# A gated cross-attention and mixture-of-experts block: row statistics, normed rows and turned keys moved from the prelude into the first batch

## The chip, the cores and the metric

The kernel runs on one core of a Trainium2 chip. The metric is device time in microseconds, of one execution. TensorE (PE) multiplies and transposes, VectorE (DVE) and ScalarE (ACT) do elementwise work and empty PSUM, GpSimd (POOL) does elementwise work and issues the indirect DMAs, SyncE (SP) issues most of the plain DMAs.

## The reference

Sixteen sequences of 128 rows, 256 wide (`x`), and a context of 16 x 128 x 64. A layer norm, a latent cross-attention with 16 heads whose gated result is added to `x`, a second layer norm, and a mixture of 64 experts (top 6 of each row, at most 384 rows an expert) with a shared SwiGLU, gated and added:

```
x = x + tanh(g_xattn) * attention(layernorm(x), ctx)
x = x + tanh(g_ffn)   * experts(layernorm(x))

q_big  = (layernorm(x) @ Wq.T) * w_kc_q     # per head
kv     = ctx * cos + rotate_half(ctx) * sin
scores = (q_big * W_qr) . (kv * W_kr)
out    = softmax(scores) @ kv, times w_kc_kv, times Wo
```

The four query-side weights are multiplied together once into one matrix, `WA`, which takes a normed row straight to what is multiplied with `kv`; `w_kc_kv` and `Wo` likewise into `WO`.

## The kernel before

There are four parts. The **prelude** (about 0 to 40 us) makes `WA` and loads and prepares the rows. The **attention** part then goes through the 16 batches (L740 on: `step(c)`), with each batch's second layer norm, routing and scatter trailing it by some steps. Then come the shared SwiGLU and the expert loop, and at the end the rows are gathered and stored. The change touches the prelude and step 0 alone.

Each engine runs its own list in program order and waits at semaphores, so the order of the work is what is written in the engine's block. Rows are handled in four quarters g of four batches.

Prelude, by engine:

- **SP** issues loads in this order (L318 to L331): quarter 0 of `x`, the first half of the head weights (`load_heads(0)`, four DMAs into `w_qr0`, `w_q0`, `w_qr1`, `w_q1`), `w_kr`, `load_heads(1)`, quarter 1, half of `w_q`, quarter 2, the other half, quarter 3, then gate, `w_kv`, `w_o` and the shared weights, and the zeroing of the slot buffer. **ACT** issues the constants, the gates and `ctx_in` (L505 to L507).
- **DVE**: `statistics(g)` (L1005 to L1014: four bn_stats, four bn_aggr, one small tensor_scalar `veps`), `normal_rows(g)` (L1016 to L1019: four tensor_scalar of 128x256 from SBUF to SBUF), `keys_leave(g)` (L1023: `kvT_all` from PSUM), `query_weights(r)` (L1027: half of `WA` from PSUM).
- **POOL**: `inverse_roots(g)` (L388, a power of -1/2 on 128x4) behind each `statistics(g)`; the three products of the rotation (L396 to L398: `rope1`, and two halves of `rope2`, which lies in `cT`); their sum twice into `kv2` (L402) and once into `kv` (L405); later the splitting of the shared weights into two rounded parts (L415, L417).
- **PE**: `fuse_keys(r)` (L660, L662), `fuse_both(r)` (L669), `fuse_query(r)` (L679), `turn_query(r)` (L689) make `WA` in two halves r; `turn_rows1(g)` (L694, eight transposes) turns a quarter's normed rows, `turn_keys(g)` (L694, four transposes) turns a quarter of the keys.
- **ACT** empties PSUM behind these: `t1T`, `t2`, `aT`, half of `WA`, and `rows_turned(g)` (L530, two copies into `xnT_all`).

Step 0 of the attention, by engine. PE: `queries(0)` (L739), `scores(0, 0)` and `scores(0, 1)` (L756), `queries(1)`, `turn_probs` (L762), `context` (L775), `scores(1, 0)`, then once `fuse_out` (L731), whose eight products DVE rounds in `output_weights` (L1045, L1047). DVE: `maxima` (L1059), `normalise` (L1083, L1086: a reciprocal and a tensor_tensor of 128x1024, both inputs in SBUF). ACT: 16 `exps` (L557), then the copies of `qT` and of the turned probabilities.

PE enters the attention part only when all rows are turned:

```
            pe.wait_ge(wa_ready, 4)
            pe.wait_ge(tr_ready, 2 * B // 4)
            pe.wait_ge(ld["gate"], 16)
            queries(0)
            scores(0, 0)
```

and the normed rows of all quarters lie in the two softmax buffers, which are free until the first `exps`:

```
        xn_all = [probs, probsT]
        xn_of = lambda b: xn_all[b // 8][:, (b % 8) // 4, (b % 4) * D:(b % 4 + 1) * D]
        keys_ps = lambda g: (A, SC[0])[g // 2][:, (g % 2) * SG:(g % 2 + 1) * SG]
```

## Time and profile before

| what | value |
|---|---|
| median of 3 runs | 687.67 us (685.12 to 693.08) |
| the profiled execution: its own time | 686.13 us |
| its span in the profile | 684.3 us |
| mean granted clock of TensorE | 0.972 of full speed |
| busy: PE, DVE, ACT, POOL | 613.7, 446.8, 335.8, 361.8 us |

The span is what the profiler sees from the first instruction to the last; 1.8 us of the execution's own time lie outside it. A median of three runs stands 1.5 us above the profiled execution, and the runs are 8 us apart from first to last. In the timelines an instruction has a start and a duration in us; "idle before" is how long its engine stood still before it, and behind the arrow is what ended that wait. Starts of neighbours overlap a little, since engines take up the next instruction before the last one has drained.

### The profile page before, as it was taken

To read this page: it belongs to the slowest core of one execution; us is meant where nothing else is said; L and a number is where in the kernel's file an instruction comes from. 1 tells how busy PE (TensorE), PEld (TensorE's weight loads), DVE (VectorE), ACT (ScalarE), POOL (GpSimd) and SP (SyncE) were. 2 spreads that over 40 slices of the span, in tenths; PEclk is the share of its full clock that TensorE was granted. 3 is DMA by queue.
4 is the path that set the end of the run, shared out by engine and by line. 5 is a ranking of instruction groups with operands and counts; after the bars stand their busy time and mean duration, and the time that the engine had idled before them with its cause. 6 is when DMAs were issued, how large, how long until landed. Compare 5 with 4: busy or idle time off the path is not lost.

```text
span 684.3 us, 12900 instructions
## 1 busy us (share of the span) xinstructions
PE 613.7 (90%) x4156; PEld 492.8 (72%) x4156; DVE 446.8 (65%) x1200; ACT 335.8 (49%) x1005; POOL 361.8 (53%) x315
## 2 busy tenths in 40 slices
PE   2787999999999998999899999999999998999900
PEld 1673888778887886778787777878787776778700
DVE  2746578888888888874565665565666565456407
ACT  1255577777776777442144443444554443344400
POOL 4640112665566645774036666657666666575750
PEclk9999999999999999999999999999999999999965
DMA  9999999312111211223669999999999999899769
GB/s 279 420 365 356 350 365 375 119 69 68 51 50 67 76 59 51 84 106 121 204 177 251 285 281 239 249 258 268 297 287 293 291 251 261 208 253 292 123 96 326
DMA packets 93889, 147.48 MB, mean 216 GB/s; under 512 B 9104, under 2 KB 67824, under 8 KB 93424
## 3 DMA queue, kind: packets, MB, share of 16 engines
q1 hardware_dynamic: 66448, 111.73, 49.2%
q0 software_dynamic: 23472, 30.65, 23.4%
q10 hardware_dynamic: 3888, 4.04, 1.7%
q8 instruction: 49, 0.80, 0.5%
q14 instruction: 32, 0.26, 0.1%
HBM read 81.73 MB, written 64.65 MB: 214 GB/s over the span
## 4 chain that ended last, share of the span: by engine, by line
PE 63%; DMA 15%; issue 8%; DVE 6%; POOL 4%; ACT 2%; SPq 1%; POOLq 1%; DVEq 0%; ACTq 0%
PE SC L934 14%; DMA y<-yo_all,home 12%; PE A L739 8%; PE bank L787 6%; PE A L963 5%; PE SC L756 5%; PE A L775 5%; PE A L967 4%; PE bank L855 3%; PE SC L762 3%; PE SC L877 3%; PE A L892 3%; POOL y L477 2%; DMA x_all<-x 2%; PE bank L814 1%
## 5 line engine op out<-in xcount | busy, mean ns | idle before, releaser
L477 POOL DMA_INDIRECT y<-yo_all,home x131 | 202.1, 1543 | 142.2 <-DVE home L1211 45.1
L934 PE MATMUL SC<-xnT_all,w_o 128*128 128x256 f32 (+5 forms) x876 | 168.2, 343 | 0.0
L934 PEld LDWEIGHTS SC<-xnT_all,w_o 128*128 128x128 f32 (+1 forms) x876 | 142.1, 187 | 10.4 <-issue 0.7
L628 ACT ACTIVATE yo_all<-A,chosen 128x256 f32<-128x256 f32 x192 | 77.1, 472 | 90.8 <-PE A L967 67.8
L439 POOL DMA_INDIRECT xbuf<-xrow,slot_row x96 | 96.4, 1004 | 27.3 <-issue 26.7
L1259 DVE TENSOR_TENSOR kvT_all<-xnT_all,SC 128x384 f32<-128x384 f32 x64 | 35.5, 554 | 98.4 <-PE SC L934 89.9
L557 ACT ACTIVATE probs<-SC,negmax 128x128 f32<-128x128 f32 x256 | 89.8, 417 | 8.2 <-DVE negmax L1059 8.2
L963 PE MATMUL A<-w_o,kvT_all 128*128 128x256 f32 x274 | 72.4, 384 | 5.4 <-ACT yo_all L628 5.4
L1197 DVE COPY xnT_all<-bank 128x384 f32<-128x384 f32 x128 | 65.4, 553 | 15.7 <-PE bank L855 14.2
L557 ACT ACTIVATION_READ_ACCUMULATOR probs<-SC,negmax 128x1 f32 x256 | 65.9, 258 | 0.0
L421 POOL TENSOR_SCALAR veps<-mv 128x1 f32<-128x1 f32 x16 | 3.7, 234 | 108.3 <-DVE mv L1070 108.3
L963 PEld LDWEIGHTS A<-w_o,kvT_all 128*128 128x128 f32 x274 | 50.1, 190 | 14.9 <-issue 6.6
L638 ACT ACTIVATE xnT_all<-SC 48x384 f32<-48x384 f32 x64 | 31.0, 484 | 60.5 <-PE SC L934 60.5
L739 PE MATMUL A<-xnT_all,fused 128*128 128x128 f32 x512 | 59.9, 275 | 0.8 <-DVE fused L1027 0.8
L739 PEld LDWEIGHTS A<-xnT_all,fused 128*128 128x128 f32 x512 | 58.5, 192 | 1.1 <-DVE fused L1027 1.0
L967 PE MATMUL A<-t,qT 64*128 64x256 f32 x274 | 51.4, 429 | 0.0
L1059 DVE TENSOR_REDUCE negmax<-SC 128x8 f32<-128x1024 f32 x32 | 38.9, 1218 | 16.3 <-PE SC L756 16.2
L635 ACT ACTIVATE xnT_all<-SC 128x384 f32<-128x384 f32 x64 | 31.5, 492 | 32.9 <-PE SC L934 32.4
L855 PE MATMUL bank<-cst,fused 128*128 128x128 f32 x274 | 44.6, 289 | 1.7 <-issue 1.7
L855 PEld LDWEIGHTS bank<-cst,fused 128*128 128x128 f32 x274 | 29.5, 143 | 22.4 <-issue 22.3
L756 PEld LDWEIGHTS SC<-kvT_all,qT 64*128 64x128 f32 x512 | 31.0, 187 | 18.0 <-issue 15.3
L1086 DVE TENSOR_TENSOR probs<-probs,rsum 128x1024 f32<-128x1024 f32 x32 | 39.2, 1225 | 1.1
(160 smaller groups left out, 991.6 us busy)
## 6 DMA issues: line engine op xcount, KB each, us to landing
w_o<-ew SPq DMA_DIRECT2D x64, 496.0 KB
xbuf<-empty SPq DMA_DIRECT2D x4, 6576.0 KB, 49.3
fused<-xbuf SPq DMA_DIRECT2D x64, 411.0 KB, 6.0
t<-ew SPq DMA_DIRECT2D x128, 48.0 KB
y<-zrow SPq DMA_DIRECT2D x2, 2432.0 KB, 30.6
y<-yo_all,home POOLq DMA_INDIRECT x131
x_all<-x SPq DMA_DIRECT2D x4, 512.0 KB, 12.9
w_q<-wq SPq DMA_DIRECT2D x2, 1024.0 KB, 14.7
```

The source lines that it names most:

```text
L439: pool.indirect_dma_start(xbuf, bass.IndirectOffsetOnAxis(ap=slot_row[:, b % NX, k:k + 1], axis=0), xrow[:, b % NX, :], None, bounds_check ...
L477: pool.indirect_dma_start(y2[e % 2], bass.IndirectOffsetOnAxis(ap=home[:, e % NS, j:j + 1], axis=0), yo[e % 4][:, j, :], None, compute_op= ...
L557: ins = act.activation(probs[:, g, n * P:(n + 1) * P], SC[g][:, n * P:(n + 1) * P], ACT.Exp, bias=negmax[:, q, h:h + 1], accum_out=sums[:, ...
L628: ins = act.activation(yo[e % 4][:, j, :], yps(j), ACT.Copy, scale=chosen[:, e % NS, 0, j:j + 1])
L739: mm = pe.matmul(A[:, a * P:(a + 1) * P], WA[:, d, a * P:(a + 1) * P], xnT_all[:, d, b * P:(b + 1) * P], start=(d == 0), stop=(d == DCH - 1))
L756: mm = pe.matmul(SC[g][:, head(a, r)], qT[rows, g * HH // 2 + a, :], kvT_all[rows, b * P:(b + 1) * P], start=True, stop=True)
L787: mm = pe.matmul(out_ps, cT_parts[x][:, a, :], WO_parts[k][:, a, :], start=((k, x, a) == (0, 0, 0)), stop=((k, x, a) == (*PARTS[-1], HC - 1)))
L855: tile = lambda d, j: pe.transpose(xt_ps[d][:, j * P:(j + 1) * P], X[e % 4][:, j, d * P:(d + 1) * P], ident)
L934: mm = pe.matmul(ps[:, lo:hi], w[:, d, a:b], XT[e % 2][:, d, lo:hi], start=(d == 0), stop=(d == DCH - 1))
L963: pe.matmul(yps(j), h0[q][:, j * P:(j + 1) * P], w_e[e % 4][:, DCH * GUW:EW], start=True, stop=False)
L967: return pe.matmul(yps(j), h1[q][half, at:at + P], w_e2[e % 4][half, :], start=False, stop=True)
L1197: dve.tensor_copy(XT[e % 2][:, d, :], xt_ps[d]).then_inc(xt_ready, 1)
```

## The change

The first batch needs only quarter 0 of the normed rows. The change loads quarter 0 of `x` behind the head weights, and the other three behind `w_q`; it moves the load of `ctx_in` from ACT's queue to SP's, behind quarter 0. On PE, quarter 1 is turned behind the keys, which themselves move behind `queries(0)`, quarters 2 and 3 in step 0. Statistics and norming on DVE, the inverse roots on POOL and the copies on ACT move with them. The normed rows have four buffers now, in `probs`, `w_kr` and `w_q1`, and the turned keys leave through the same two PSUM banks as the rows. The wait for the gate's weights moves behind `fuse_out`.

```diff
-        xn_all = [probs, probsT]
+        xn_parts = [nc.alloc_sbuf_tensor_at(f"xn{g}", [P, B // 4, D], F32, offset=sbuf_at[place] + skip)
+                    for g, (place, skip) in enumerate((("probs", 0), ("w_kr", 0), ("w_q1", 0), ("w_q1", B // 4 * D * 4)))]
...
-        keys_ps = lambda g: (A, SC[0])[g // 2][:, (g % 2) * SG:(g % 2 + 1) * SG]
+        keys_ps = lambda g: rows_ps[g % 2]
...
-            load_rows(0)
             load_heads(0)
             sp.dma_start(w_kr[:, :, :], wkr).then_inc(ld["kr"], 16)
             load_heads(1)
-            load_rows(1)
+            load_rows(0)
+            sp.dma_start(ctx_raw, ctx_in).then_inc(ld["ctx"], 16)
             load_queries(0)
-            load_rows(2)
             load_queries(1)
-            load_rows(3)
+            for g in range(1, 4):
+                load_rows(g)
...
-            inverse_roots(1)
             pool.wait_ge(rope_step, 3)
...
-            inverse_roots(2)
-            inverse_roots(3)
+            for g in range(1, 4):
+                inverse_roots(g)
             pool.tensor_tensor(kv[:, :, :], rope1[:, :, :], rope2, ALU.add).then_inc(rope_step, 1)
...
-            act.dma_start(ctx_raw, ctx_in).then_inc(ld["ctx"], 16)
...
             second_product(0)
+            second_product(1)
             rows_turned(0)
-            second_product(1)
-            rows_turned(1)
             third_product(0)
-            rows_turned(2)
             query_weights(0)
             third_product(1)
-            rows_turned(3)
             query_weights(1)
...
+            act.wait_ge(rope_step, 3)
             queries(0)
...
+                if c == 0:
+                    rows_turned(2)
                 if there(c):
                     probs_leave(c, 0)
                     probs_leave(c, 1)
+                if c == 0:
+                    rows_turned(3)
...
+            rows_turned(1)
             exps(0, 0)
...
             def turn_keys(g):
                 pe.wait_ge(kv2_ready, 2)
-                pe.wait_ge(*((t1_ready, 2) if g < 2 else (t2_ready, 2)))
+                pe.wait_ge(tr_ready, g % 2 + 1)
+                wait(pe, kt_ready, g - 1)
...
             pe.wait_ge(wa_ready, 4)
-            pe.wait_ge(tr_ready, 2 * B // 4)
-            pe.wait_ge(ld["gate"], 16)
+            pe.wait_ge(tr_ready, 2)
             queries(0)
+            for g in range(4):
+                turn_keys(g)
+            turn_rows1(1)
             scores(0, 0)
...
                 if there(c + 1):
                     queries(c + 1)
+                if c == 0:
+                    turn_rows1(2)
...
                     context(c, 1)
                 if c == 0:
+                    turn_rows1(3)
+                    pe.wait_ge(tr_ready, 8)
                     fuse_out()
                     pe.wait_ge(wo_ready, HP)
+                    pe.wait_ge(ld["gate"], 16)
...
             statistics(0)
+            normal_rows(0)
+            query_weights(0)
+            query_weights(1)
             statistics(1)
-            normal_rows(0)
-            statistics(2)
-            normal_rows(1)
-            statistics(3)
-            normal_rows(2)
             for g in range(B // 4):
                 keys_leave(g)
-            normal_rows(3)
-            query_weights(0)
-            query_weights(1)
+            normal_rows(1)
+            statistics(2)
...
                     maxima(c, 1)
+                if c == 0:
+                    normal_rows(2)
+                    statistics(3)
+                if there(c):
                     normalise(c, 0)
...
                     normalise(c, 1)
+                if c == 0:
+                    normal_rows(3)
```

On GpSimd, from the inverse roots of quarter 0 on, before (`rstd` is an inverse root, `rope` and `cT` the rotation's products, the two `kv` of 128x16x64 are `kv2`):

```order
L388 TENSOR_TENSOR rstd<-veps,mhalf 128x4 [waits var_ready,rstd_ready]
L396 TENSOR_TENSOR rope<-qT,cst 128x1024 [waits ld_const,ld_ctx]
L397 TENSOR_TENSOR cT<-qT,cst 128x16x32
L398 TENSOR_TENSOR cT<-qT,cst 128x16x32
L388 TENSOR_TENSOR rstd<-veps,mhalf 128x4 [waits var_ready]
L402 TENSOR_TENSOR kv<-rope,cT 128x16x64 [waits rope_step]
L402 TENSOR_TENSOR kv<-rope,cT 128x16x64
L388 TENSOR_TENSOR rstd<-veps,mhalf 128x4 [waits var_ready] x2
L405 TENSOR_TENSOR kv<-rope,cT 128x1024
```

and after the change:

```order
L389 TENSOR_TENSOR rstd<-veps,mhalf 128x4 [waits var_ready,rstd_ready]
L397 TENSOR_TENSOR rope<-qT,cst 128x1024 [waits ld_const,ld_ctx]
L398 TENSOR_TENSOR cT<-qT,cst 128x16x32
L399 TENSOR_TENSOR cT<-qT,cst 128x16x32
L402 TENSOR_TENSOR kv<-rope,cT 128x16x64 [waits rope_step]
L402 TENSOR_TENSOR kv<-rope,cT 128x16x64
L389 TENSOR_TENSOR rstd<-veps,mhalf 128x4 [waits var_ready] x3
L405 TENSOR_TENSOR kv<-rope,cT 128x1024
```

The five rotation and `kv2` products now stand in one run behind the first inverse root, and `kv` waits for the last three inverse roots.

On VectorE, from the small tensor_scalar of quarter 0's statistics on, after the change (`xn_50` is quarter 0 of the normed rows, `xn_51` quarter 1, `fused` holds `WA`):

```order
L1018 TENSOR_SCALAR veps<-mv 128x4 [waits ln_step]
L1025 TENSOR_SCALAR xn_50<-x_all,mv,rstd 128x256 [waits rstd_ready]
L1025 TENSOR_SCALAR xn_50<-x_all,mv,rstd 128x256 x3
L1033 COPY fused<-A 128x512 [waits wa_done]
L1033 COPY fused<-SC 128x512 [waits wa_done]
L1012 BN_STATS stats<-x_all 128x6 [waits ld_x1]
L1012 BN_STATS stats<-x_all 128x6 x3
L1015 BN_AGGR mv<-stats 128x2 [waits ln_step] x4
L1018 TENSOR_SCALAR veps<-mv 128x4 [waits ln_step]
L1029 COPY kvT_all<-bank 128x512 [waits kt_done] x4
L1025 TENSOR_SCALAR xn_51<-x_all,mv,rstd 128x256 [waits t2_done,rstd_ready]
L1025 TENSOR_SCALAR xn_51<-x_all,mv,rstd 128x256 x3
```

Before, the statistics of quarter 1 stood between the statistics and the norming of quarter 0, and the copies into `fused` were the last of the prelude:

```order
L1014 TENSOR_SCALAR veps<-mv 128x4 [waits ln_step]
L1008 BN_STATS stats<-x_all 128x6 [waits ld_x1]
L1008 BN_STATS stats<-x_all 128x6 x3
L1011 BN_AGGR mv<-stats 128x2 [waits ln_step] x4
L1014 TENSOR_SCALAR veps<-mv 128x4 [waits ln_step]
L1019 TENSOR_SCALAR probs<-x_all,mv,rstd 128x256 [waits rstd_ready]
L1019 TENSOR_SCALAR probs<-x_all,mv,rstd 128x256 x3
```

Now the norming of quarter 0 follows directly on the inverse root that GpSimd makes of its statistics.

On TensorE, between `queries(0)` and the first scores, before:

```order
L689 MATMUL SC<-cst,aT 128x128 x7
L739 MATMUL A<-xnT_all,fused 128x128 [waits ld_gate,tr_ready,wa_ready]
L739 MATMUL A<-xnT_all,fused 128x128 x15
L756 MATMUL SC<-kvT_all,qT 128x128 [waits kt_ready,qT_ready]
L756 MATMUL SC<-kvT_all,qT 128x128 x15
```

and after, from the last of the four groups of key transposes on, all of which stand behind `queries(0)` (`kv` is `kv2` here, `bank` one of two PSUM banks):

```order
L692 MATMUL bank<-cst,kv 128x128 [waits kt_ready,tr_ready,kv2_ready]
L692 MATMUL bank<-cst,kv 128x128 x3
L692 MATMUL bank<-cst,xn_51 128x128 [waits tr_ready,kt_ready,xn_ready]
L692 MATMUL bank<-cst,xn_51 128x128 x3
L692 MATMUL bank<-cst,xn_51 128x128 [waits tr_ready]
L692 MATMUL bank<-cst,xn_51 128x128 x3
L751 MATMUL SC<-kvT_all,qT 128x128 [waits kt_ready,qT_ready]
L751 MATMUL SC<-kvT_all,qT 128x128 x15
L734 MATMUL A<-xnT_all,fused 128x128 x16
```

Four groups of key transposes and the eight transposes of quarter 1 stand between `queries(0)` and the scores now, with waits for the copies and the norming on VectorE in between.

## Rows read from the trace of the kernel before

**Rows 1.** The chain of waits from 0 to 75 us: start us, us, what.

```profile
7.81 14.09 DMA x_all<-x
...
23.65 2.35 DVE veps L1014
25.99 1.29 DVE probs L1019 x4
```

**Rows 2.** Windows: stretch and length, busy us (instructions) by engine, clock, DMA share, GB/s.

```profile
5.00:10.00 5.00, 0.00 (x0) 0.00 (x0) 1.85 (x9) 0.20 (x1) 1.05 (x1) 1.00 1.03 330
...
55.00:60.00 5.00, 4.89 (x30) 2.87 (x32) 0.07 (x2) 1.39 (x2) 0.00 (x0) 0.66 1.06 372
...
140.00:155.00 15.00, 14.98 (x132) 12.59 (x131) 13.12 (x32) 11.41 (x47) 9.19 (x11) 1.00 0.19 68
```

**Rows 3.** Timeline of PE: start us, us, line, out<-in, count [idle before <-releaser].

```profile
11.90 0.70 PE L660 MATMUL A<-w_q,w_qr 128*64 128x128 f32 x4 [11.90 <-DMA w_q<-wkcq]
...
17.27 0.69 PE L660 MATMUL A<-w_q,w_qr 128*64 128x128 f32 x4 [1.69 <-DMA w_q<-wkcq]
...
27.33 1.42 PE L694 MATMUL bank<-cst,probs 128*128 128x128 f32 x8 [3.42 <-DVE probs L1019]
...
35.51 1.95 PE L679 MATMUL SC<-w_q,t 128*64 128x256 f32 x16
...
38.57 1.09 PE L689 MATMUL SC<-cst,aT 128*128 128x128 f32 x8
40.45 3.84 PE L739 MATMUL A<-xnT_all,fused 128*128 128x128 f32 x32 [0.78 <-DVE fused L1027]
45.39 2.06 PE L756 MATMUL SC<-kvT_all,qT 64*128 64x128 f32 x32 [1.10 <-ACT qT L547]
...
55.11 1.86 PE L762 MATMUL SC<-cst,probs 128*128 128x128 f32 x8 [1.70 <-DVE probs L1086]
```

**Rows 4.** Timeline of POOL.

```profile
7.49 1.05 POOL L388 TENSOR_TENSOR rstd<-veps,mhalf 128x4 f32<-128x4 f32 x1 [5.88 <-DVE veps L1014]
10.73 2.35 POOL L396 TENSOR_TENSOR rope<-qT,cst 128x1024 f32<-128x1024 f32 x1 [2.19 <-DMA qT<-ctx_in]
...
14.25 1.26 POOL L398 TENSOR_TENSOR cT<-qT,cst 128x512 f32<-128x512 f32 x1
...
21.30 4.66 POOL L402 TENSOR_TENSOR kv<-rope,cT 128x1024 f32<-128x1024 f32 x2
...
35.91 1.36 POOL L415 CAST w_sgu_high<-w_sgu 128x1408 fp32r<-128x1408 f32 x1 [3.34 <-DMA w_sd<-shd]
37.35 3.18 POOL L417 TENSOR_TENSOR w_sgu_low<-w_sgu,w_sgu_high 128x1408 fp32r<-128x1408 f32 x1
...
273.66 0.73 POOL L429 TENSOR_TENSOR x_low<-x2T,x_high 128x256 fp32r<-128x256 f32 x1
```

**Rows 5.** Timeline of DVE, its row at 35.93 from a narrow window.

```profile
5.45 1.41 DVE L1008 BATCH_NORM_STATS2 stats<-x_all 128x6 f32<-128x256 f32 x4 [1.00 <-DMA x_all<-x]
...
18.26 1.40 DVE L1008 BATCH_NORM_STATS2 stats<-x_all 128x6 f32<-128x256 f32 x4 [10.92 <-DMA x_all<-x]
...
32.56 1.29 DVE L1023 COPY kvT_all<-A 128x512 f32<-128x512 f32 x2 [2.21 <-PE A L694]
...
35.93 1.48 DVE L1019 TENSOR_SCALAR probsT<-x_all,mv,rstd 128x256 f32<-128x256 f32 x1
...
50.79 0.20 DVE L1083 RECIPROCAL rsum<-sums 128x8 f32<-128x8 f32 x1 [1.84 <-ACT probs L557]
...
53.59 0.20 DVE L1083 RECIPROCAL rsum<-sums 128x8 f32<-128x8 f32 x1 [1.33 <-ACT probs L557]
...
273.71 0.77 DVE L1128 TENSOR_TENSOR cum<-cum,mask 128x64 f32<-128x64 f32 x1
```

**Rows 6.** Timeline of ACT.

```profile
31.98 1.01 ACT L521 COPY aT<-SC 128x1024 f32<-128x1024 f32 x1 [2.61 <-PE SC L679]
```

**Rows 7.** One line of DVE: durations in ns (min/median/max), first and last start.

```profile
L1128 DVE TENSOR_TENSOR cum<-cum,mask x16: 193/317/768, 105.0 to 304.2; 128x64 f32<-128x64 f32 x16
```

More of the change, by code:

```diff
@@ L183, in program @@
         aT = nc.alloc_sbuf_tensor_at("aT", [P, HP, D], F32, offset=sbuf_at["w_q1"])
-        xn_all = [probs, probsT]
-        xn_of = lambda b: xn_all[b // 8][:, (b % 8) // 4, (b % 4) * D:(b % 4 + 1) * D]
+        xn_parts = [nc.alloc_sbuf_tensor_at(f"xn{g}", [P, B // 4, D], F32, offset=sbuf_at[place] + skip)
+                    for g, (place, skip) in enumerate((("probs", 0), ("w_kr", 0), ("w_q1", 0), ("w_q1", B // 4 * D * 4)))]
+        xn_of = lambda b: xn_parts[b // 4][:, b % 4, :]
         ctx_raw = qT[:, :, :].rearrange("p a b -> p (a b)").rearrange("p (b c) -> p b c", c=DC)
@@ L674, in fuse_query @@
                 pe.wait_ge(t2_ready, r + 1)
-                if r:
-                    pe.wait_ge(kt_ready, 4)
                 for n in half(r):
@@ L683, in turn_query @@
                 pe.wait_ge(at_ready, r + 1)
-                if r == 0:
-                    pe.wait_ge(kt_ready, 2)
                 for n in half(r):
@@ L698, in turn_rows1 @@
                 pe.wait_ge(xn_ready, 4 * g + 4)
+                wait(pe, kt_ready, 4 * (g > 0))
                 for d in range(DCH):
@@ L710, in _ @@
             fuse_both(0)
+            fuse_both(1)
             pe.wait_ge(ld["const"], 32)
             turn_rows1(0)
-            fuse_both(1)
-            turn_rows1(1)
             fuse_query(0)
-            for g in range(B // 4):
-                turn_keys(g)
-            turn_rows1(2)
             turn_query(0)
             fuse_query(1)
-            turn_rows1(3)
             turn_query(1)
@@ L827, in step @@
                     project(c - 1)
+                if (c + 1) % 4 == 0 and c + 1 < B:
+                    pe.wait_ge(tr_ready, 2 * (c + 1) // 4 + 2)
                 if there(c + 1):
                     queries(c + 1)
+                if c == 0:
+                    turn_rows1(2)
                 if there(c):
@@ L1017, in normal_rows @@
                 dve.wait_ge(rstd_ready, g + 2)
+                if g:
+                    dve.wait_ge(*((t2_done, 2) if g == 1 else (wa_done, 2)))
                 for b in range(4 * g, 4 * g + 4):
```

## The prediction

> **What bounds the kernel now.** I read the windows first, to see which part a change at the front can reach. From about 70 us on, TensorE is the bound: in the window 140 to 155 it is busy for 14.98 of 15 us [rows 2]. What the change gains or loses before that moves everything behind it by the same amount, so the question is only when `fuse_out` and the first scores of step 1 start.
>
> Then the chain of waits for the first 75 us. Its longest piece is a transfer of `x` issued at 7.81 that takes 14.09 us: quarter 2, which lands at 21.90. Behind it come quarter 2's statistics, a `veps` of 2.35 us, and the norming of quarter 1 [rows 1]. Only then, at 27.33, does TensorE go on, after 3.42 us of standing still, and the query weights stand behind that in its list [rows 3]. So rows that the first batch does not need hold up `WA`. That is the wait which the change takes away.
>
> The `veps` row is the second thing to see. It is a tensor_scalar on 128x4, and takes 2.35 us. It starts at 23.65; GpSimd's two `kv2` additions, 4.66 us together, start at 21.30 and end at 25.96, and `veps` ends at 26.00 [rows 1, 4]. The same happens to the last norming instruction at 35.93: 1.48 us, where four of them together take 1.29 elsewhere, beside a GpSimd cast that runs from 35.91 to 37.27 [rows 1, 4, 5]. A tensor_scalar from SBUF to SBUF that meets a running GpSimd instruction waits until that instruction ends. It also holds for a tensor_tensor with both inputs in SBUF: the one at 273.71 takes 0.77 us for 64 columns, where its line's shortest takes 0.19, beside a GpSimd subtraction that ends at 274.39 [rows 4, 5, 7].
>
> **Loads.** By the window from 5 to 10 us the queues move 330 GB/s [rows 2]. The head weights no longer stand behind quarter 0 (512 KB) and no longer share with `ctx_in` (512 KB): 1,024 KB at 330 GB/s is 3.1 us, so TensorE starts at 8.75 where it was 11.90. The second half of the head weights comes 5.37 us later (11.90 to 17.27), so 14.1. Quarter 0 follows as quarter 1 did, 1.0 us behind (17.27 to 18.26): 15.1 [rows 3, 5]. `ctx_in`, of the same size, lands about 16.4, with something for the switch between transfers. The halves of `w_q` come next, about 2.5 us each at this rate, and are in time for what uses them.
>
> **Norming of quarter 0.** From quarter 0's statistics (5.45) to the end of its inverse root (7.49 + 1.05) it was 3.1 us, so the root ends at 18.2 [rows 4, 5]. TensorE has fused the keys by about 20 and waits for the normed rows. On GpSimd nothing now separates that root from the rotation's products, since `ctx_in` is there by then. GpSimd takes up the first product as its root ends, before the root's semaphore has reached VectorE. The four norming instructions then meet five GpSimd products in a row: from 10.73 to 15.51 the three of the rotation took 4.78 us, and a `kv2` addition takes 2.33 [rows 4].
>
> How the two engines take turns there no row shows; the ends are these. If the norming never has to wait, it is done at 18.3 + 1.3 = 19.6. If it waits for all five products, at 18.2 + 4.78 + 4.66 + 1.4 = 29.0. I take turns in strict alternation, since the cast of rows 4 got in between the third and the fourth norming instruction, which stood ready behind one another: so each of the four waits for one product. That is 4.78 + 2.33 + 0.6 for the norming itself, and the norming ends at 25.9.
>
> The Trainium skill (SBUF — State Buffer, "Who interferes with whom") says that VectorE and GpSimd share a pair of SBUF ports as an exclusive lock, that the loser blocks for the whole instruction, and that issue order decides who blocks. The rows at 23.65 and 35.93 agree; no row tests a run of instructions on both sides.
>
> **To the first scores.** From 27.33 (turned rows) to 31.98, when ACT takes up the product of `fuse_query(0)`, it was 4.65 us, with TensorE at half clock after its idle time (1.42 us for eight transposes, 1.09 at full clock) [rows 3, 6]. Now TensorE starts these rows at 25.95, after six us of idle, so 30.6. The copy takes 1.01; `turn_query(0)` 1.09; `fuse_query(1)` 1.95; another copy 1.01; `turn_query(1)` 1.09; the copies into `WA` 0.78 [rows 3, 6]. The keys and rows that filled these gaps before have left, so it is a plain sum: `queries(0)` starts at 37.55 where it was 40.45. That is 2.9 us won.
>
> It is given back at once. Behind `queries(0)` (3.84, to 41.4) come the keys: 0.7 until VectorE has the first of them, four copies at 0.6 each (1.29 for two) [rows 5], then quarter 1's norming (1.3), then its eight transposes (1.09). The scores stand behind these in TensorE's list and start at 47.0; before, they started 1.1 us behind `queries(0)`, at 45.39 [rows 3]. So +1.6 us. TensorE stands still for 2.3 us there. After 1.70 us of idle at 55.11 eight transposes took 1.86, and the granted clock of 55 to 60 is 0.66; after 1.69 us at 17.27 nothing slowed [rows 2, 3]. Half clock would cost 0.4 on the transposes and 0.8 on the scores. As rows fall both ways, I take half of it, 0.6, between 0 and 1.2. Together **+2.2 us**.
>
> **Step 0.** VectorE gets the norming of quarter 2 (1.3) and the statistics of quarter 3 (1.9) before `normalise(0, 0)`. It waited there 1.84 us for the exponentials, and 1.33 before the second half [rows 5]: 3.2 us of cover for 3.2 of work, cost 0. Without the cover it would be up to 3.2. The eight transposes of quarter 2 lie in a gap of TensorE. Those of quarter 3 stand before `fuse_out`, which also waits until ACT has copied them out: 1.09 and about 0.6, estimated from ACT's 1.01 for twice the width [rows 3, 6]: **+1.7 us**, since every instruction there waits for the one before.
>
> The last part is GpSimd again. `kv` now waits for the inverse root of quarter 3, whose statistics end as `normalise(0, 0)` starts. Root (1.05) and `kv` (2.33) then lie beside the two `normalise`, each with two SBUF inputs. Either `kv` runs first and the second `normalise` waits about 2.1 us for it, as at 273.71 [rows 4, 5], or it waits itself, `context` comes 0.6 later, and the norming of quarter 3 is caught in turn by the weight splits behind `kv` (1.36 and 3.18 us [rows 4]); that again costs about two. Bounds 0 and 3.2 (one split in full); I take **+2.1 us**.
>
> The sum is 2.2 + 1.7 + 2.1 = 6.0 us on the profiled execution's 686.13: **692.1 us**. The median of the runs shown is 687.67, 1.5 above that execution, so against the median it is 4.4 us, or 0.6%.
>
> **The rivals.**
>
> *The norming goes through unhindered.* If `ctx_in` lands after the inverse root, GpSimd waits for it and the four norming instructions run in their 1.3 us. Then TensorE goes on at 19.7 without a long idle, at full clock, and `fuse_query(0)` ends at 22.7 instead of 30.6: 7.9 us sooner, 692.1 - 7.9 = 684.2 us, faster than before. It decides from the point where `ctx_in` comes later than 18.2. For it: before, on ACT's queue, it landed only at 10.73, five us after quarter 0 [rows 4, 5]. Against it: only 1.0 to 1.3 us of data lie between quarter 0 and it, and 3.1 us of work.
>
> *One wait only.* The norming waits for the first product (2.35) and then runs its four instructions together, ending at 21.9, 4.0 us before 25.9: 686.4 to 688.1, by the clock that TensorE then has.
>
> *GpSimd keeps its turn.* A waiting VectorE instruction is not served between two GpSimd instructions that stand ready. `veps` at 23.65 may be such a case, since the first `kv2` addition had just ended when it came; the cast at 35.91 says only that GpSimd gets its turn. Then the norming waits for all five products and ends at 29.0: 3.1 us more, 695.2 us, slower by 1.1%.
>
> *The change does not do what it says.* If quarter 0 lands no earlier than quarter 2 did, or step 0 hides its added work wholly while the first scores come as before, the time stays near 686.
>
> **How the numbers follow.** Alternation 0.50 (its own range 689 to 695); one wait 0.15; unhindered 0.13; GpSimd keeps its turn 0.17; no effect 0.05. The 1% that a measurement of this kernel can tell from no change is 6.9 us about 687.67. Above 694.5 lie most of the third-named rival's 0.17 and a tenth or so of alternation: 0.22. Below 680.8 none of the cases lies by its sum; without the 2.1 and the 0.6 the unhindered one comes to 681.5, so 0.05. The rest, 0.73, is within 1%. The range runs from 683, just under the unhindered case, to 696.5, above the case where GpSimd keeps its turn.
>
> **What would show it.** TensorE's first matmul near 8.75 and the second half near 14.1. The four norming instructions of quarter 0: alternation makes each of the first three wait 1 to 2.4 us, one wait makes only the first long, and unhindered shows 1.3 us together. `queries(0)` near 37.5, the first scores near 47 and not right behind it; one of the two `normalise`, or `kv`, longer than alone; `fuse_out` about 6 us later than before. I am wrong if the norming ends before 22, if the scores start before 45.4, or if TensorE's time per step behind 80 us changes.

## The result: 691.62 us, and the profile after

The changed kernel takes 691.62 us in the median of 20 runs (688.53 to 699.10), the kernel before 686.76 in 20 runs beside them (683.68 to 693.58). The ratio is 1.006, with a 95% interval from 1.0035 to 1.0084: 0.6% slower, within the 1% that the prediction named as what can be told from no change, and still a loss. Ratios and their intervals leave out slow executions, which are over 1.5% above the fastest of the same kernel, and medians do not, so a ratio need not be that of the two medians. The profiled execution takes 689.92 us with a span of 688.1, where before had 686.13 and 684.3. The mean granted clock is 0.968 of full speed, where it was 0.972.

GpSimd's timeline of the changed kernel, first the rotation, then step 0; it answers to [rows 4]:

```profile
17.19 1.05 POOL L389 TENSOR_TENSOR rstd<-veps,mhalf 128x4 f32<-128x4 f32 x1 [15.58 <-DVE veps L1018]
18.23 2.33 POOL L397 TENSOR_TENSOR rope<-qT,cst 128x1024 f32<-128x1024 f32 x1
20.53 1.29 POOL L398 TENSOR_TENSOR cT<-qT,cst 128x512 f32<-128x512 f32 x1
21.79 1.30 POOL L399 TENSOR_TENSOR cT<-qT,cst 128x512 f32<-128x512 f32 x1
23.16 4.69 POOL L402 TENSOR_TENSOR kv<-rope,cT 128x1024 f32<-128x1024 f32 x2
...
56.06 2.52 POOL L405 TENSOR_TENSOR kv<-rope,cT 128x1024 f32<-128x1024 f32 x1
58.52 2.35 POOL L415 CAST w_sgu_high<-w_sgu 128x1408 fp32r<-128x1408 f32 x1
60.96 3.16 POOL L417 TENSOR_TENSOR w_sgu_low<-w_sgu,w_sgu_high 128x1408 fp32r<-128x1408 f32 x1
```

VectorE's timeline of the changed kernel, which answers to [rows 5]:

```profile
18.28 7.37 DVE L1025 TENSOR_SCALAR xn<-x_all,mv,rstd 128x256 f32<-128x256 f32 x4 [1.24 <-POOL rstd L389]
...
44.40 1.37 DVE L1025 TENSOR_SCALAR xn<-x_all,mv,rstd 128x256 f32<-128x256 f32 x4
...
49.56 2.36 DVE L1062 TENSOR_REDUCE negmax<-SC 128x8 f32<-128x1024 f32 x2 [1.99 <-PE SC L751]
...
55.14 1.23 DVE L1089 TENSOR_TENSOR probs<-probs,rsum 128x1024 f32<-128x1024 f32 x1
...
56.78 2.88 DVE L1089 TENSOR_TENSOR probs<-probs,rsum 128x1024 f32<-128x1024 f32 x1
59.59 6.70 DVE L1025 TENSOR_SCALAR xn<-x_all,mv,rstd 128x256 f32<-128x256 f32 x4
```

Four norming instructions take 1.37 us at 44.40, when GpSimd is idle. The four of quarter 0 take 7.37, and those of quarter 3, at 59.59, take 6.70. In narrow windows of the same timeline the first of the rows at 18.28 can be read alone, then the second, then the fourth:

```profile
18.28 2.44 DVE L1025 TENSOR_SCALAR xn<-x_all,mv,rstd 128x256 f32<-128x256 f32 x1 [1.24 <-POOL rstd L389]
20.64 1.34 DVE L1025 TENSOR_SCALAR xn<-x_all,mv,rstd 128x256 f32<-128x256 f32 x1
...
23.16 2.49 DVE L1025 TENSOR_SCALAR xn<-x_all,mv,rstd 128x256 f32<-128x256 f32 x1
```

The first ends at 20.72, 0.16 behind the end of GpSimd's first product (18.23 + 2.33 = 20.56). The second ends at 21.98, 0.16 behind the second product (20.53 + 1.29 = 21.82). The fourth ends at 25.65, 0.15 behind the first `kv2` addition (23.16 + half of 4.69 = 25.50). Each waits for exactly one GpSimd instruction, and is served before the next. GpSimd loses nothing here: its two additions take 4.69 us and 4.66 before [rows 4]. In step 0 it is made to wait too: its cast at 58.52 meets the second normalise, which ends at 59.66, and takes 2.35 us, where before it took 1.36 [rows 4].

TensorE's timeline of the changed kernel, which answers to [rows 3], and below it two windows of 5 us and one of 15 in the columns of [rows 2]:

```profile
8.89 0.70 PE L662 MATMUL A<-w_q,w_qr 128*64 128x128 f32 x4 [8.89 <-DMA w_q<-wkcq]
...
14.09 0.44 PE L662 MATMUL A<-w_q,w_qr 128*64 128x128 f32 x4 [1.71 <-DMA w_q<-wkcq]
...
25.80 1.94 PE L692 MATMUL bank<-cst,xn 128*128 128x128 f32 x8 [7.76 <-DVE xn L1025]
...
37.38 3.84 PE L734 MATMUL A<-xnT_all,fused 128*128 128x128 f32 x32 [0.78 <-DVE fused L1033]
...
45.82 1.68 PE L692 MATMUL bank<-cst,xn 128*128 128x128 f32 x8 [2.07 <-DVE xn L1025]
47.43 3.07 PE L751 MATMUL SC<-kvT_all,qT 64*128 64x128 f32 x32
...
66.34 1.09 PE L692 MATMUL bank<-cst,xn 128*128 128x128 f32 x8 [0.79 <-DVE xn L1025]
68.17 1.08 PE L726 MATMUL bank<-w_o,w_kv 128*64 128x256 f32 x8 [0.73 <-ACT xnT_all L529]
...
75.50 1.16 PE L751 MATMUL SC<-kvT_all,qT 64*128 64x128 f32 x16 [0.98 <-DVE WO_low L1050]
```

```profile
25.00:30.00 5.00, 4.20 (x24) 2.96 (x24) 0.65 (x1) 1.17 (x2) 2.86 (x2) 0.59 1.06 447
45.00:50.00 5.00, 4.18 (x34) 3.85 (x36) 2.97 (x13) 1.17 (x2) 1.01 (x1) 0.66 1.07 375
...
140.00:155.00 15.00, 14.98 (x133) 12.60 (x132) 12.75 (x33) 11.40 (x42) 9.33 (x12) 1.00 0.16 58
```

TensorE starts three us sooner, then stands for 7.76 us until quarter 0 is normed, and goes on at a granted clock of 0.59. It stands again for 2.07 before the first scores (0.66 in that window). In the window from 140 to 155 us it is as busy as before: 14.98 of 15 us. The scores of step 1, `scores(1, 1)`, start at 75.50, where the kernel before had them at 68.06: 7.44 us later. The spans differ by 3.8 only, and the medians by 4.9. Experiments 1 to 5 ask where the 7.4 come from, 6 and 7 where the difference goes.

### The profile page after: what moved, and what is told of

Same layout as the page of the kernel before. It is cut to its first block, busy times and chain, and to the rows that moved or that the text cites. A ratio compares the mean times of both kernels' runs of the same rounds, so it can differ in the third digit from the quotient of the medians.

```text
span 688.1 us, 12906 instructions
## 1 busy us (share of the span) xinstructions
PE 613.5 (89%) x4156; PEld 492.1 (72%) x4156; DVE 456.6 (66%) x1200; ACT 335.0 (49%) x1005; POOL 361.3 (53%) x315
## 4 chain that ended last, share of the span: by engine, by line
PE 71%; DMA 10%; DVE 7%; issue 5%; ACT 3%; POOL 2%; SPq 1%; POOLq 1%; DVEq 0%; ACTq 0%
PE SC L938 17%; PE A L734 8%; DMA y<-yo_all,home 7%; PE bank L782 7%; PE A L967 7%; PE A L971 5%; PE SC L751 5%; PE A L770 4%; PE SC L881 4%; PE bank L859 4%; PE SC L757 3%; PE A L896 3%; DVE xn L1025 2%; POOL y L477 2%; ACT probs L554 2%
## 5 line engine op out<-in xcount | busy, mean ns | idle before, releaser
L967 PEld LDWEIGHTS A<-w_o,kvT_all 128*128 128x128 f32 x274 | 50.5, 192 | 14.1 <-issue 6.0
L1089 DVE TENSOR_TENSOR probs<-probs,rsum 128x1024 f32<-128x1024 f32 x32 | 40.8, 1276 | 1.1
```

The lines of the kernel that those rows point to most:

```text
L967: pe.matmul(yps(j), h0[q][:, j * P:(j + 1) * P], w_e[e % 4][:, DCH * GUW:EW], start=True, stop=False)
```

## The experiments

The theory: in this kernel VectorE and GpSimd take turns, one instruction for one, wherever both have SBUF-to-SBUF work ready. That makes the norming of quarter 0 six us longer, and costs some more in step 0. The rivals for the first place are the prediction's: one wait only, or GpSimd keeping its turn. A rival of another kind is that the loads alone set the start, so that taking the rotation away from the norming would do nothing. Experiments 1 to 5 are edits of the changed kernel. Beside experiments 1 to 4 the kernel before took 684.98 us in the median of 29 runs; the ratios are to it.

**1. The rotation behind the norming of quarter 0.**

```diff
             inverse_roots(0)
+            pool.wait_ge(xn_ready, 4)
             pool.wait_ge(ld["ctx"], 16)
```

> The changed kernel, with one wait more: GpSimd starts the rotation only when VectorE has normed quarter 0. Theory (the norming takes turns with GpSimd's products, one wait each): the four norming instructions take 1.4 us together instead of 7.37, TensorE goes on at about 19.8 instead of 25.80 and with less half clock, queries(0) starts at about 29.8 to 31.5 instead of 37.38, and fuse_out 6 to 7.5 us earlier than in the changed kernel; time about 684 to 686, ratio to before 0.995 to 1.000. The second meeting of kv and normalise (2.88 us) and the late norming of quarter 3 stay as they are. Rival (the norming was held up by something else, such as its data or the root): it still takes over 5 us and the time stays near 691.

Measured: 685.14 us (12 runs), ratio to the kernel before 0.9952, interval 0.9907 to 0.9997. The interval lies wholly below the changed kernel's (1.0035 to 1.0084), so the wait makes the changed kernel faster. Against the kernel before it is level by the medians and barely faster by the ratio. VectorE's and TensorE's timelines of it:

```profile
18.65 1.38 DVE L1026 TENSOR_SCALAR xn<-x_all,mv,rstd 128x256 f32<-128x256 f32 x4 [1.24 <-POOL rstd L389]
...
52.36 6.71 DVE L1026 TENSOR_SCALAR xn<-x_all,mv,rstd 128x256 f32<-128x256 f32 x4
```

```profile
20.18 1.07 PE L693 MATMUL bank<-cst,xn 128*128 128x128 f32 x8
21.17 1.95 PE L680 MATMUL SC<-w_q,t 128*64 128x256 f32 x16
...
30.19 3.84 PE L735 MATMUL A<-xnT_all,fused 128*128 128x128 f32 x32 [0.78 <-DVE fused L1034]
...
38.64 1.97 PE L693 MATMUL bank<-cst,xn 128*128 128x128 f32 x8 [2.07 <-DVE xn L1026]
...
60.93 1.08 PE L727 MATMUL bank<-w_o,w_kv 128*64 128x256 f32 x8 [0.73 <-ACT xnT_all L530]
```

The norming falls from 7.37 to 1.38 us, and TensorE's eight transposes from 1.94 to 1.07, at full clock. `queries(0)` starts at 30.19, 7.2 us sooner, and `fuse_out` at 60.93, 7.24 sooner. So the collision of quarter 0's norming with the rotation costs 7.2 us of this front: 5.6 by which the turned rows start sooner (20.18 for 25.80), and 1.6 from TensorE's clock in the transposes and `fuse_query(0)` behind them. The loads alone don't set the start. The second collision is untouched: quarter 3 still takes 6.71.

**2. The addition `kv` ahead of the late roots, the weight splits behind `fuse_out`.** This takes GpSimd out of step 0's way and leaves quarter 0 as it is.

```diff
+            pool.tensor_tensor(kv[:, :, :], rope1[:, :, :], rope2, ALU.add).then_inc(rope_step, 1)
             for g in range(1, 4):
                 inverse_roots(g)
-            pool.tensor_tensor(kv[:, :, :], rope1[:, :, :], rope2, ALU.add).then_inc(rope_step, 1)
...
             pool.wait_ge(t1_done, 2)
+            pool.wait_ge(wo_done, 1)
             split(0,
```

> The changed kernel, with GpSimd's kv moved ahead of the inverse roots of quarters 1 to 3, and the weight splits held back until fuse_out runs. Theory (the second place is the same port): the second normalise takes 1.23 us instead of 2.88, the norming of quarter 3 takes 1.4 instead of 6.70, TensorE's 0.79 us wait ahead of quarter 3's transposes goes; fuse_out 2.4 us earlier than the changed kernel's 68.17, time about 689, ratio to before about 1.002 to 1.004. Rival (these waits are hidden behind TensorE's own work): the rows get shorter but fuse_out starts within 0.5 us of 68.2 and the time stays near 691.5.

Measured: 688.56 us (12 runs), ratio 1.0042, interval 1.0001 to 1.0083. VectorE's and TensorE's timelines of step 0:

```profile
57.79 1.22 DVE L1090 TENSOR_TENSOR probs<-probs,rsum 128x1024 f32<-128x1024 f32 x1
58.93 1.38 DVE L1026 TENSOR_SCALAR xn<-x_all,mv,rstd 128x256 f32<-128x256 f32 x4
```

```profile
65.02 1.08 PE L727 MATMUL bank<-w_o,w_kv 128*64 128x256 f32 x8 [0.73 <-ACT xnT_all L530]
```

The second normalise falls from 2.88 to 1.22, the norming of quarter 3 from 6.70 to 1.38, and TensorE no longer waits ahead of that quarter's transposes. `fuse_out` comes 3.15 us sooner, where 2.4 were expected, though the head weights landed 0.7 later in this execution. About 1.6 us of this are TensorE's clock. The first scores are at half clock here as well (3.68 us for 2.06), but ahead of the second turned probabilities TensorE now stands still for 0.28 us instead of 2.20, and these transposes take 1.09 for 1.92 and the product behind them 1.08 for 1.89. The times show less: the two ratios, 1.006 and 1.0042, are 1.2 us apart, and their intervals overlap, so by the times alone it isn't settled that anything was gained.

**3. Both.** Edits 1 and 2 together.

> Both edits together. Theory: the gains add, fuse_out about 9 to 10 us earlier than in the changed kernel (58 to 59, before it was 60.9), time 682 to 684.5, ratio to before 0.992 to 0.998. What is left of the changed kernel's loss is then the keys and quarter 1 between queries(0) and the first scores and quarter 3's transposes. Rival (the loss is mainly the order on TensorE, not the port): the time stays at or above that of before.

Measured: 681.48 us (12 runs), ratio 0.9947, interval 0.9917 to 0.9978. `queries(0)` starts at 30.20 and `fuse_out` at 56.46, 11.7 us sooner than in the changed kernel and 4.3 sooner than in the kernel before. Both came out lower than expected (58 to 59 for `fuse_out`, 682 to 684.5 for the time); in the trace the same 1.6 us of clock as in experiment 2 make up most of the difference in `fuse_out`. So the order that the change makes is worth having as soon as GpSimd's work is out of its way.

**4. Also the first scores ahead of quarter 1.** Beside both edits, TensorE begins `scores(0, 0)` behind the first two turned quarters of keys; quarters 1 to 3 of the rows are normed and turned in step 0, their statistics made in the prelude. ACT's and VectorE's lists follow. TensorE's part:

```diff
             queries(0)
-            for g in range(4):
-                turn_keys(g)
-            turn_rows1(1)
+            turn_keys(0)
+            turn_keys(1)
             scores(0, 0)
+            turn_keys(2)
+            turn_keys(3)
```

> Both edits, and the first scores of batch 0 directly behind the keys of quarters 0 and 1, with the turning of rows 1 and 2 moved later in step 0 and the statistics of quarters 1 to 3 into VectorE's idle time of the prelude. Theory (the wait between queries(0) and the first scores, 47.43 against 41.2, is VectorE's chain of key copies and norming): scores start within 1.6 us of the end of queries(0), at about 35, 10 us earlier than before's 45.39; fuse_out at about 53, 8 us earlier than before; time 677 to 680, ratio to before 0.985 to 0.992. Rival (step 0 has no room for the moved work): the scores come early but fuse_out is less than 3 us earlier than in the third kernel.

Measured: 675.51 us (6 runs), ratio 0.9842, interval 0.9793 to 0.9891. TensorE's timeline of it:

```profile
37.65 1.16 PE L753 MATMUL SC<-kvT_all,qT 64*128 64x128 f32 x16 [0.44 <-DVE kvT_all L1034]
...
54.60 1.08 PE L728 MATMUL bank<-w_o,w_kv 128*64 128x256 f32 x8 [0.73 <-ACT xnT_all L531]
```

The first scores stand 1.3 us behind `queries(0)`, where they stood 6.2 behind it in the changed kernel, and no half clock follows. In this execution the second half of the head weights landed at 16.72 instead of 14.09, and `fuse_out` still came at 54.60. By its own sign the rival came true: that is only 1.9 us sooner than in experiment 3 (56.46), and not 3. But the weights had landed at 14.52 there, 2.2 sooner. From the start of `queries(0)` to `fuse_out` it is 22.1 us here and 26.3 there, so step 0 had the room. The median lies 6.0 us below experiment 3's and below the 677 to 680 expected. That is more than the front gives, and where the rest comes from is not shown. With an interval that ends at 0.9891 this version is faster than the kernel before; whether by 2% isn't settled by six runs.

**5. The first product in two halves.** The same work of GpSimd in shorter pieces tells the three accounts of the turns apart: by alternation the second norming instruction then waits for half a product.

```diff
-            pool.tensor_tensor(rope1[:, :, :], ctx_raw, over(const["cos"]), ALU.mult).then_inc(rope_step, 1)
+            for r in range(2):
+                part = slice(r * B // 2, (r + 1) * B // 2)
+                pool.tensor_tensor(rope1[:, part, :], ctx_raw[:, part, :], over(const["cos"])[:, part, :], ALU.mult).then_inc(rope_step, 1)
...
-            pool.wait_ge(rope_step, 3)
+            pool.wait_ge(rope_step, 4)
```

(The waits of ScalarE and TensorE for these products count one more as well.)

> The changed kernel, with the first rotation product cut into two halves of eight batches, so that the norming of quarter 0 meets four products of 1.25 us and then kv2, not one of 2.35, two of 1.3 and kv2. Theory (strict alternation, one GpSimd instruction for each norming instruction): the norming ends after the fourth product, 7.37 us becomes about 5.3, TensorE goes on about 2 us earlier than 25.80. Rival 1 (the norming waits until GpSimd has done a fixed stretch of work, or for kv2's first half whatever stands before): it stays within 0.5 us of 7.4. Rival 2 (one wait only and the rest is slow for another reason): the first instruction shortens by about 1.1 us and the other three stay as they are.

Measured in one execution (688.02 us, which says nothing of the time by itself), VectorE's and GpSimd's timelines:

```profile
18.40 5.16 DVE L1027 TENSOR_SCALAR xn<-x_all,mv,rstd 128x256 f32<-128x256 f32 x4 [1.24 <-POOL rstd L389]
```

```profile
18.36 2.53 POOL L399 TENSOR_TENSOR rope<-qT,cst 128x512 f32<-128x512 f32 x2
...
22.11 1.30 POOL L401 TENSOR_TENSOR cT<-qT,cst 128x512 f32<-128x512 f32 x1
```

Four instructions of GpSimd lie beside four of VectorE, and the norming ends with the fourth: 22.11 + 1.30 = 23.41, and 18.40 + 5.16 = 23.56. One wait only would have ended it near 21 (the first half product ends at 19.63, four short instructions behind it), and GpSimd keeping its turn not before the two `kv2` additions end, at 28.1. Both are refuted. The norming is 2.2 us shorter, TensorE goes on 2.1 sooner (23.71 for 25.80), and `fuse_out` starts 2.2 sooner, at 65.97.

**6. Both kernels again, unchanged, two profiles of each.** Disputed: why 7.4 us of front leave 3.8 of span.

> The kernel before, unchanged, profiled once more. Disputed: between the start of the first product of scores(1,1) and the end of the span the first two profiles leave 616.2 us for the kernel before and 612.6 us for the changed one. Theory (the expert stage differs that much from execution to execution, whatever the front does): scores(1,1) starts at 68 to 69 us, and what is left behind it lies anywhere from 612 to 619 us, with a mean over the two repeats within 2 us of that of the changed kernel. Rival (the later front is systematically paid back in the expert stage, since something there is released by a clock of its own, such as a transfer): 616 us or more in both repeats of the kernel before, 613 us or less in both of the changed one.

> The changed kernel, unchanged, profiled once more. Theory: scores(1,1) starts at 75 to 76 us, 7 us later than in the kernel before, and what is left behind it lies anywhere from 612 to 619 us. Rival: 613 us or less in both repeats.

> Second repeat of the kernel before, as the first: theory 612 to 619 us left behind scores(1,1), rival 616 us or more.

> Second repeat of the changed kernel, as the first: theory 612 to 619 us left behind scores(1,1), rival 613 us or less.

Measured, in us:

| profile | start of `scores(1, 1)` | left behind it | span |
|---|---|---|---|
| before, the first | 68.06 | 616.2 | 684.3 |
| before, again | 72.47 | 614.7 | 687.2 |
| before, again | 73.81 | 617.5 | 691.3 |
| after, the first | 75.50 | 612.6 | 688.1 |
| after, again | 76.10 | 614.7 | 690.8 |
| after, again | 78.12 | 614.0 | 692.1 |

I had expected the front of the kernel before at 68 to 69 both times, and missed it by four and five us. I had expected that of the changed kernel at 75 to 76; its second repeat is two us later, with a `queries(0)` of 5.47 us for 3.84, at a lower granted clock. The front of the kernel before is not fixed. VectorE's, GpSimd's and TensorE's timelines of the first repeat show why:

```profile
35.76 6.56 DVE L1019 TENSOR_SCALAR probsT<-x_all,mv,rstd 128x256 f32<-128x256 f32 x4
```

```profile
35.55 1.36 POOL L415 CAST w_sgu_high<-w_sgu 128x1408 fp32r<-128x1408 f32 x1 [3.10 <-DMA w_sd<-shd]
36.99 3.16 POOL L417 TENSOR_TENSOR w_sgu_low<-w_sgu,w_sgu_high 128x1408 fp32r<-128x1408 f32 x1
40.22 0.61 POOL L415 CAST w_sd_high<-w_sd 128x512 fp32r<-128x512 f32 x1
40.91 1.26 POOL L417 TENSOR_TENSOR w_sd_low<-w_sd,w_sd_high 128x512 fp32r<-128x512 f32 x1
```

```profile
42.38 1.64 PE L694 MATMUL bank<-cst,probsT 128*128 128x128 f32 x8 [4.12 <-DVE probsT L1019]
```

The kernel before has the same collision, at another place: the norming of its quarter 3 beside the weight splits, which a DMA releases. The norming ends at 42.32, 0.15 behind the fourth of those GpSimd instructions (40.91 + 1.26 = 42.17). In the second repeat it takes 5.60 us, and `queries(0)` takes 6.17 for 3.84, at a lower granted clock. In the profile that the prediction read, VectorE's timeline has the same four instructions so:

```profile
34.96 2.45 DVE L1019 TENSOR_SCALAR probsT<-x_all,mv,rstd 128x256 f32<-128x256 f32 x4
```

There the norming was early, and three of its four instructions were through before the cast at 35.91 [rows 4, 5]. So I predicted from an execution in which the kernel before had come off lightly at this place: `queries(0)` started at 40.45 there, and at 46.50 and 45.51 in the repeats. In step 0 it had paid about 1.6 us that the repeats did not pay: the second turned probabilities, 1.86 for 1.09 [rows 3], and the product behind them, 1.94 for 1.08, at the lower clock. Over three profiles each the fronts stand at 71.5 and 76.6 in the mean, 5.1 us apart, beside 4.9 of the medians.

What is left behind `scores(1, 1)` is 616.1 us in the mean before and 613.8 after. The two repeats alone differ by 1.8 (616.1 and 614.3), within the theory's 2 us, and the rival's bounds fail in each kernel. The spread is in the expert loop and behind it. Up to the last addition of the shared part the time from `scores(1, 1)` is 270.0 to 270.7 us in all twelve profiles of this study. From there to TensorE's last product it is 308.9 to 315.5, and from that to the end of the span 31.3 to 35.0. The largest value of the loop is the second repeat of the kernel before, and one from the middle is the changed kernel's first profile; the timelines of VectorE and TensorE, first for the changed kernel, then for that repeat:

```profile
346.03 1.28 DVE L1200 SCALAR_TENSOR_TENSOR x_all<-A,gt,x_all 128x1024 f32<-128x1024 f32 x1 [2.60 <-PE A L896]
...
656.84 0.70 PE L971 MATMUL A<-t,qT 64*128 64x256 f32 x4
```

```profile
344.46 1.28 DVE L1191 SCALAR_TENSOR_TENSOR x_all<-A,gt,x_all 128x1024 f32<-128x1024 f32 x1 [2.61 <-PE A L892]
...
659.96 0.70 PE L967 MATMUL A<-t,qT 64*128 64x256 f32 x4
```

It is 310.81 in the one and 315.50 in the other, for the same loop.

**7. The kernel before, its splits behind all norming.** If the collision of experiment 6 is what a typical execution pays, taking it away must show in the median.

```diff
             pool.wait_ge(t1_done, 2)
+            pool.wait_ge(xn_ready, 16)
             split(0,
```

> The kernel before with one wait more: GpSimd begins the splitting of the shared weights only when all sixteen norming instructions are done. In the two repeats of the kernel before the four norming instructions of quarter 3 began at 35.76 and 36.62, beside the splits that began at 35.55 and 35.44, and took 6.49 and 5.53 us; in the profile read for the prediction they began at 34.96, nine tenths of a us ahead of the splits, and took 2.45. Theory (this race between a DMA that releases the splits and the norming moves the start of the kernel before by up to 4 us, and a typical execution pays for it): quarter 3 is normed in 1.38 us, fuse_out starts near 60 (59 to 61.5, later by as much as the loads land later), scores(1,1) near 67 to 68; the median falls by 2 to 4 us against the kernel before in the same call, ratio 0.994 to 0.997. Rival (the collision is rare outside these two profiles, or is hidden): the front as in the first profile of before, 60.8 and 68.1, and ratio 0.998 to 1.002. What is left behind scores(1,1) stays between 612 and 619 us under both.

Measured: 686.09 us (12 runs) beside 687.71 for the kernel before, ratio 1.000, interval 0.9968 to 1.0031. Its VectorE and TensorE timelines:

```profile
35.25 1.37 DVE L1020 TENSOR_SCALAR probsT<-x_all,mv,rstd 128x256 f32<-128x256 f32 x4
```

```profile
59.41 1.03 PE L732 MATMUL bank<-w_o,w_kv 128*64 128x256 f32 x8
...
66.70 1.16 PE L757 MATMUL SC<-kvT_all,qT 64*128 64x128 f32 x16 [0.98 <-DVE WO_low L1048]
```

In the trace the edit does what the theory said: 1.37 us for the norming, `queries(0)` at 40.74 (46.50 and 45.51 in the repeats), `fuse_out` at 59.41, `scores(1, 1)` at 66.70. The 1.4 us by which `fuse_out` is sooner than the first profile's 60.77 are not the norming, since `queries(0)` starts no sooner than its 40.45; they are TensorE's clock in step 0. The time doesn't follow: 2 to 4 us were expected, 1.6 came in the medians, the interval allows 2.2 at most, and the ratio lies where the rival put it. So the collision exists in the kernel before, but that most executions pay it in full isn't shown, and two profiles out of three may be more than its share.

## Why the prediction was right in its total, and where its steps were off

| step | predicted | measured |
|---|---|---|
| first matmul, second half of the head weights, quarter 0 | 8.75, 14.1, 15.1 | 8.89, 14.09, 15.15 |
| inverse root of quarter 0 ends | 18.2 | 18.24 |
| norming of quarter 0 ends | 25.9 | 25.65 |
| turned rows, `queries(0)` start | 25.95, 37.55 | 25.80, 37.38 |
| first scores and their maxima against before | +2.2 | +2.96 |
| from the maxima to `fuse_out` | +3.8 | +4.44 |
| `fuse_out` against before | +6.0 | +7.40 |
| profiled execution against before's 686.13 | +6.0 | +3.8 |
| median against the median before | +4.4 | +4.9 |

**The chain was right up to `queries(0)`.** Every number up to there holds within 0.25 us, the norming by alternation among them, and experiment 5 shows that it is alternation. The gain of three us was there (37.38 for 40.45), and experiment 1 shows that it would have been ten but for the rotation. The Trainium skill (SBUF — State Buffer, "Who interferes with whom") says that whoever issues first holds the shared pair for its whole instruction. The trace agrees for each single instruction (the first norming instruction ends 0.16 us behind the first product), and adds that in the collisions read here the engine that waited was served next.

**The half clock was mis-sized.** The prediction took 0.6 us for it, with bounds of 0 and 1.2. Eight transposes took 1.68 us for 1.09, and the first sixteen score products are read 2.13 after their start (47.43 to 49.56), where it was 1.21 before. That is 0.6 and 0.9, so 1.5, more than the upper bound. Without it the first scores would have lost about 1.45, and the prediction's plain sum had 1.6. The prediction took only half because a row at 17.27 seemed to show idle time that slowed nothing. It misread that row. Here is the second group of these four products behind that idle time in the kernel before, and behind 1.71 us of idle time in the changed kernel, from TensorE's timelines:

```profile
17.75 0.64 PE L662 MATMUL A<-w_q,w_qr 128*64 128x128 f32 x4
```

```profile
14.35 0.39 PE L664 MATMUL A<-w_q,w_qr 128*64 128x128 f32 x4
```

In the kernel before such a group took 0.64 us ahead of the idle time as well. At 17.27 TensorE was at its slower speed already, on both sides of the idle time, so the row could not show that idle time is free.

**The term for GpSimd in step 0 was named as an either-or, and both came.** The prediction took 2.1 us for one wait, at the second normalise or at quarter 3's norming. The second normalise took 2.88 us for 1.23, so 1.65, and the norming was caught by the splits as well. But of its 5.3 us of excess only 0.79 reach TensorE, the idle time ahead of the transposes at 66.34; the rest lies beside TensorE's own work. Together 2.4, within the bounds of 0 to 3.2. Quarter 3's transposes and their copy cost 1.09 + 0.73 = 1.8 for the 1.7 predicted. The term that the prediction put at nothing, quarter 2's norming and quarter 3's statistics under cover of the exponentials, held, with 0.17 us of idle time left: the first normalise came 1.2 us later behind the maxima, the second no later.

**The total stands nearer than its parts.** The front lost 7.4 us by the first two profiles, where 6.0 were predicted: 0.8 more up to the maxima, 0.6 more behind them. The time lost 3.8 in the profiled executions and 4.9 in the medians. What made it smaller is not in the changed code: the profile of before was an execution with an early norming of quarter 3, and the expert loop and its end differ by several us from one execution to the next. So it is in part luck that the forecast of 692.1 us stands 0.5 from the median: the loss of the front was put too low, and less of it than that reached the time. The first is shown by the repeats for the profiles; how often it strikes, experiment 7 leaves open. It also stays open whether the 2.4 us by which the part behind `scores(1, 1)` was shorter after the change (616.1 to 613.8, unrounded) are more than its spread: six profiles don't tell that.

**The rivals.** One wait only and GpSimd keeping its turn are refuted by experiment 5. The unhindered case did not come about by itself: GpSimd's first product follows the inverse root without idle time, at 18.23, so `ctx_in` had landed. It is what experiment 1 makes: its profiled execution took 684.59 us, where the prediction worked out 684.2 for it. That the change does nothing is refuted by the fronts: quarter 0 landed at 15.15, and the first scores came 2.04 later than before.

## What to carry to other kernels

Before work is moved ahead, read what the other engine of a shared port will be doing at the new time: here six us of waiting came not from the moved work but from the work that it met, and one wait on GpSimd's side gave them back. Take turns into the sum: in every collision read here a run of n short instructions beside a run of long ones cost n of the long ones. And look at a second profile of the kernel before when a DMA decides the order of two engines, because a front that looks fixed in one execution may move: here by 4.4 and 5.8 us in two repeats.

## What the runs showed of the hardware

- VectorE and GpSimd alternated one for one in every collision that was read: four tensor_scalar of 128x256, 1.37 us alone, took 7.37, 5.16, 6.70, 6.56 and 5.60 us, by the four GpSimd instructions that they met. VectorE's instruction ended 0.15 us behind GpSimd's where single rows could be read, and GpSimd was not slowed by the norming beside the rotation (4.69 and 4.66 us for the same two additions). Where it came second it waited in its turn: a cast took 2.35 us beside a normalise, 1.36 without.
- The rows of a waiting VectorE instruction show it as busy: 2.44 us for an instruction of 0.4. In the profile's busy time VectorE rose from 446.8 to 456.6 us with the same 1200 instructions.
- The length of the last idle time alone does not tell when the granted clock falls. After 1.70 us of idle ahead of the second turned probabilities eight transposes took 1.86 us in the first profile of the kernel before, and 1.09 in its two repeats and in experiment 7. The 2.07 or 2.08 us ahead of quarter 1's transposes were followed by the lower clock in all seven profiles that have them (three of the changed kernel, experiments 1, 2, 3 and 5), but at different places: in experiment 1 the transposes took 1.97 us, in the changed kernel's first profile 1.68, and in experiments 2, 3 and 5 1.09, with 3.5 to 3.7 for the 32 score products behind them (2.06 in the kernel before). Transposes and scores together lost 1.5 to 1.6 us each time.
